# Linear attention with fp32 energies in four row groups, and one mask in four made by ScalarE and GpSimd

## The edit

The energies become fp32 products of 32 rows each: group `g` of four heads lies in rows 32g to 32g+31 of the rotated queries and keys, and its product writes a PSUM bank of its own. Nothing is split or spread, and no transfer places the queries: ScalarE writes four copies of the rotated queries, each scaled per row by a 0/1 column that keeps one head of each group (`part_heads`). Of the four masks of a chunk VectorE makes three; the fourth group's energies are copied by ScalarE and multiplied by the causal mask in place by GpSimd. GpSimd makes cosine and sine products. The state is kept as the three chunk sums, formed one sample ahead, and multiplied with all later queries at once (`carried`). The zeroing of `q_heads` falls away. The order of each engine's step is new.

```diff
@@ TensorE: energies, carried state @@
-                def spread_parts(s, i):
...
-                def energy(s, p, n):
-                    c, g = divmod(n, G0)
-                    if c == 0:
-                        eng.wait_ge(q_placed[g], s * PLACED + PLACED)
-                        eng.wait_ge(emptied[(KS + g) % 2], nth(KS + g, s))
-                    eng.wait_ge(masked_done, s * 16 + max(n - 1, 0))
-                    eng.matmul(ps_e[n % 2][:, :], k_stack[:, p, g, c * P:(c + 1) * P],
-                               q_heads[:, p, g, :, c * P:(c + 1) * P],
-                               start=True, stop=True).then_inc(energy_done, 1)
+                def energy(s, p, c):
+                    if c == 0:
+                        eng.wait_ge(rot_done, 2 * s + 2)
+                        eng.wait_ge(q_heads_done, s + 1)
+                    eng.wait_ge(masked_done, (s * T + c) * BY_VECTOR)
+                    eng.wait_ge(copied_done, s * T + c)
                     for g in range(G0):
+                        rows = slice(32 * g, 32 * g + 32)
+                        eng.matmul(ps_e[g][:, :], kr[p][rows, c * P:(c + 1) * P], q_heads[rows, p, :, c * P:(c + 1) * P],
+                                   start=True, stop=True).then_inc(energy_done, 1)
+                def carried(s, p):
+                    eng.wait_ge(emptied[1], nth(SUMS, s))
+                    eng.wait_ge(gated_done, s)
+                    for c in range(T - 1):
+                        out = slice((c + 1) * P, N)
+                        eng.matmul(ps_o[:, out], state[:, p, c, :], qr[p][:, out], start=(c == 0), stop=False, skip_group_check=True)
@@ TensorE: order of a step, after @@
                 def step(s, front, late, ahead, p):
                     energy(s, p, 0)
                     if front is not None:
+                        turn(front, late)
+                    carried(s, p)
                     if front is not None:
                         project(front, Q)
                         project(front, Q_ROT)
+                    if late is not None:
+                        turn_gated(late, front)
+                    energy(s, p, 1)
                     values(s, p, 0)
...
+                    energy(s, p, 2)
+                    values(s, p, 1)
...
+                    if late is not None:
+                        turn_normed(late)
+                    energy(s, p, 3)
+                    values(s, p, 2)
                     if late is not None:
                         product_out(late)
                     if front is not None:
+                        turn_k(front, 1 - p)
+                    values(s, p, 3)
                     if front is not None:
+                        sums(front, 1 - p)
@@ ScalarE @@
+                def copy_energy(s, c, before):
+                    if c >= 2 or before is not None:
+                        eng.wait_ge(av_done, s * T + c - 1)
+                    n = 4 * c + BY_VECTOR
+                    eng.wait_ge(energy_done, s * 16 + n + 1)
+                    eng.activation(masked[:, n % MASKED, :], ps_e[BY_VECTOR][:, :], ACT.Copy).then_inc(copied_done, 1)
+                def part_heads(s, p, before):
+                    eng.wait_ge(rot_done, 2 * s + 1)
+                    if before is not None:
+                        eng.wait_ge(energy_done, before * 16 + 16)
+                    for j in range(J0):
+                        last = eng.activation(q_heads[:, p, j, :], qr[p][:, :], ACT.Copy, scale=head_of_four[:, j:j + 1])
+                    last.then_inc(q_heads_done, 1)
@@ GpSimd @@
+                def mask_copy(s, c):
+                    eng.wait_ge(copied_done, s * T + c + 1)
+                    rows = masked[:, (4 * c + BY_VECTOR) % MASKED, :].rearrange("p (j n) -> p j n", j=J0)
+                    eng.tensor_tensor(rows, rows, causal[:, :].unsqueeze(1).to_broadcast([P, J0, P]), ALU.mult).then_inc(copy_masked, 1)
+                def step(s, front, late, ahead, p):
+                    if late is not None:
+                        gate_output(late)
+                    mask_copy(s, 0)
+                    if front is not None:
+                        turn_by_position(front, 0)
+                    if late is not None:
+                        late_rstd(late)
+                    mask_copy(s, 1)
+                    if front is not None:
+                        turn_by_position(front, 1)
+                    mask_copy(s, 2)
                     if ahead is not None:
                         norm_rstd(ahead)
+                    if front is not None:
+                        place_values(front, 1 - p)
+                    mask_copy(s, 3)
@@ VectorE @@
+                def masks(s, c, before):
+                    if c >= 2 or before is not None:
+                        eng.wait_ge(av_done, s * T + c - 1)
+                    for g in range(BY_VECTOR):
+                        n = 4 * c + g
+                        eng.wait_ge(energy_done, s * 16 + n + 1)
+                        eng.tensor_tensor(masked[:, n % MASKED, :].rearrange("p (j n) -> p j n", j=J0),
+                                          ps_e[g][:, :].rearrange("p (j n) -> p j n", j=J0),
+                                          causal[:, :].unsqueeze(1).to_broadcast([P, J0, P]), ALU.mult).then_inc(masked_done, 1)
```

More of the change, by code:

```diff
@@ L232, in linear_attention @@
         qr = [m.sb(f"qr{p}", [P, N]) for p in (0, 1)]
[L233 to L237, removed]
+        kr = [m.sb(f"kr{p}", [P, N]) for p in (0, 1)]
+        q_heads = m.sb("q_heads", [P, 2, J0, N])
         k_tok, v_tok = m.sb("k_tok", [P, 2, T, D]), m.sb("v_tok", [P, 2, T, D])
         gate = m.sb("gate", [P, 2, N])
-        MASKED = G0 + 2
+        MASKED = 2 * G0
         masked = m.sb("masked", [P, MASKED, J0 * P])
-        state = m.sb("state", [P, D])
+        state = m.sb("state", [P, 2, T - 1, D])
         gated = m.sb("gated", [P, N])
@@ L246, in linear_attention @@
         var_eps2, rstd2, shift2 = m.sb("var_eps2", [P, T]), m.sb("rstd2", [P, T]), m.sb("shift2", [P, T])
-        on, oT, wo_g = xn, gated, m.sb("wo_g", [P, D])
-        ps_t, ps_e, ps_o, ps_s, ps_y = m.ps("ps_t"), [m.ps("ps_e0"), m.ps("ps_e1")], m.ps("ps_o"), m.ps("ps_s"), m.ps("ps_y")
+        on, oT, wo_g = m.sb("on", [P, T, D]), m.sb("oT", [P, N]), m.sb("wo_g", [P, D])
+        ps_e, ps_o, ps_t = [m.ps(f"ps_e{g}") for g in range(G0)], m.ps("ps_o"), m.ps("ps_t")
+        ps_y = ps_t
         ps_p = [m.ps("ps_p0"), m.ps("ps_p1")]
@@ L281, in _ @@
                     w.load_x(eng, a, k, s)
[L283 to L301, removed]
             @block.gpsimd
@@ L317, in times_cosine @@
                     eng.tensor_tensor(act[name][:, :], act[name][:, :], cos[:, :], ALU.mult).then_inc(cos_done, 1)
[L319 to L323, removed]
+                    eng.wait_ge(emptied[1], nth(2 * i + 1, s))
+                    eng.tensor_tensor(act[name + "_rot"][:, :], act[name + "_rot"][:, :], sin[:, :], ALU.mult).then_inc(sin_done, 1)
                 def place_values(s, p):
@@ L345, in late, with gate_output @@
                     eng.tensor_tensor(rstd2[:, :], var_eps2[:, :], minus_half[:, :], ALU.pow).then_inc(rstd2_done, 1)
+                def gate_output(s):
                     eng.wait_ge(y_done, s)
                     eng.tensor_tensor(wo_g[:, :], wo[:, :], k.gates[:, s, 0, :], ALU.mult).then_inc(wo_g_done, 1)
[L349 to L353, removed]
+                def step(s, front, late, ahead, p):
[10 more added lines that the diff above has]
+                    mask_copy(s, 2)
                     if ahead is not None:
                         norm_rstd(ahead)
+                    if front is not None:
+                        place_values(front, 1 - p)
+                    mask_copy(s, 3)
+                def late(s):
+                    gate_output(s)
+                    late_rstd(s)
                 norm_rstd(0)
-                front(0, 0)
+                turn_by_position(0, 0)
+                turn_by_position(0, 1)
+                place_values(0, 0)
                 norm_rstd(1)
-                w.zero_heads(eng, 1).then_inc(heads_zero, 1)
-                eng.wait_ge(heads_zero, 1)
                 k.sweep(eng)
@@ L373, in _, with turn @@
                 eng.wait_ge(w_ready, 2)
-                def turn(s):
+                def turn(s, late):
                     eng.wait_ge(xn_done, s + 1)
-                    eng.wait_ge(k_tok_done, s)
+                    if late is not None:
+                        eng.wait_ge(x_done, late)
                     for t in range(T):
@@ L419, in sums, with turn_k @@
[L419 to L425, removed]
-                        eng.matmul(ps_o[:, out], state[:, :], qr[p][:, out], start=False, stop=False, skip_group_check=True)
-                    if c < T - 1:
-                        eng.matmul(ps_s[:, 0:D], k_tok[:, p, c, :], v_tok[:, p, c, :], start=(c == 0),
```

(156 more changed lines are left out.)

114 lines of the change are left out of this document (32 added, 82 removed).

## The computation

```python
q = silu(x @ Wq); k = silu(x @ Wk); v = x @ Wv      # split into heads
q = rope(q); k = rope(k)                            # t * cos + rot * sin
energy = einsum('bhnd,bhmd->bhnm', q, k) * tril     # causal mask, no softmax
out = einsum('bhnm,bhmd->bhnd', energy, v)
out = out * sigmoid(x @ Wg1 @ Wg2)
out = layernorm(out) * ln_w + ln_b
return out @ Wo
```

## The kernel as it stood

| | before |
|---|---|
| median time, us | 935.6 |
| profiled execution, us | 936.28 |
| its span, us | 934.4 |
| TensorE (PE) busy, us | 799.5 |
| VectorE (DVE) busy, us | 619.3 |
| ScalarE (ACT) busy, us | 454.8 |
| GpSimd (POOL) busy, us | 449.0 |
| mean granted TensorE clock | 0.93 |
| linear attention: first energies start, last output sum ends | 39.87 and 260.21 us |

### One profiled run, no edit

How to read it: one execution, slowest core, us unless ns; L and a number is a source line. 1 busy time by engine, 2 the same in 40 slices (tenths; PEclk the granted TensorE clock), 3 DMA queues, 4 the chain that set the end, 5 groups by cost and what they waited for, 6 DMA issues and landing times. The chain is left out here.

```text
span 934.4 us, 15172 instructions
## 1 busy us (share of the span) xinstructions
PE 799.5 (86%) x4856; PEld 532.9 (57%) x4856; DVE 619.3 (66%) x1403; ACT 454.8 (49%) x830; POOL 449.0 (48%) x454
## 2 busy tenths in 40 slices
PE   4598888998669988796879899999999999886786
PEld 3355555666458866695445465656565656433676
DVE  2657566776548576583476787878787777706674
ACT  2434444444124365430237475757575757543653
POOL 5634223332124143453008485848484858584343
PEclk9889899999859999997689999999999999987799
DMA  6311111111010000200000000000000000000011
GB/s 201 99 29 39 29 46 45 45 46 46 2 51 1 4 12 1 62 1 26 0 1 1 1 1 2 1 2 0 1 0 1 1 2 1 1 1 1 1 35 58
DMA packets 24664, 20.95 MB, mean 22 GB/s; under 512 B 6338, under 2 KB 19377, under 8 KB 24474
## 3 DMA queue, kind: packets, MB, share of 16 engines
q1 hardware_dynamic: 24218, 20.04, 8.0%
q0 software_dynamic: 384, 0.13, 0.1%
HBM read 9.53 MB, written 2.11 MB: 12 GB/s over the span
## 5 line engine op out<-in xcount | busy, mean ns | idle before, releaser
L1923 DVE TENSOR_REDUCE a_top<-a_ps_m 128x1 f32<-128x512 f32 x256 | 167.0, 667 | 60.7 <-PE a_ps_m L1702 60.1
L1841 ACT ACTIVATE a_expo<-a_ps_s 128x512 f32<-128x512 f32 x256 | 148.7, 604 | 79.7 <-PE a_ps_s L1712 75.4
L1653 POOL TENSOR_TENSOR a_expo_sum<-a_expo_sum,a_expo 128x512 f32<-128x512 f32 x112 | 146.6, 1309 | 19.6 <-ACT a_expo L1841 8.4
L1702 PE MATMUL a_ps_m<-a_key_hi,a_q_hi 128*128 128x512 f32 x256 | 108.9, 429 | 13.1 <-DVE a_top L1923 9.9
L661 DVE TENSOR_TENSOR masked<-ps_e,causal 128x512 f32<-128x512 f32 x128 | 86.1, 684 | 44.3 <-PE ps_e L415 44.1
L1711 PE MATMUL a_ps_s<-a_q_both,a_key_hi 128*128 128x512 f32 x256 | 111.3, 435 | 3.1 <-ACT a_expo L1841 2.7
L1653 POOL TENSOR_TENSOR a_expo_sum<-a_expo 128x512 f32<-128x512 f32 x56 | 71.9, 1284 | 67.3 <-ACT a_expo L1841 67.2
L1712 PE MATMUL a_ps_s<-a_q_hi,a_key_lo 128*128 128x512 f32 x256 | 102.2, 399 | 0.0
L415 PE MATMUL ps_e<-q_heads,k_stack 128*128 128x512 f32 x128 | 62.7, 550 | 25.0 <-DMA q_heads<-q_stack 23.5
L1892 DVE RECIPROCAL a_inverse<-a_total 128x64 f32<-128x64 f32 x128 | 66.5, 533 | 22.9 <-ACT a_total L1830 22.9
L1711 PEld LDWEIGHTS a_ps_s<-a_q_both,a_key_hi 128*128 128x128 f32 x256 | 48.7, 190 | 57.1 <-ACT a_expo L1841 41.8
(11 more groups left out here) (350 smaller groups left out, 1752.1 us busy)
## 6 DMA issues: line engine op xcount, KB each, us to landing
q_heads<-q_stack SPq DMA_DIRECT2D x128, 64.0 KB, 2.0
x<-in_L_attn_x_dram SPq DMA_DIRECT2D x8, 256.0 KB, 2.8
gates<-gate_scratch SPq DMA_DIRECT2D x1, 2048.0 KB, 7.3
out_dram<-x SPq DMA_DIRECT2D x8, 256.0 KB, 2.3
wmod<-in_L_wmod_dram SPq DMA_DIRECT2D x2, 384.0 KB, 3.5
f_wo<-in_L_attn_W_O_dram SPq DMA_DIRECT2D x1, 512.0 KB
z_w<-in_L_ffn_w_dram SPq DMA_DIRECT2D x2, 256.0 KB
cos<-in_cos_dram SPq DMA_DIRECT2D x1, 256.0 KB
```

The lines of the kernel that those rows point to most:

```text
L1653: eng.tensor_tensor(expo_sum[:, h % RING, :], expo[:, h % RING, 0, :] if t == 1 else expo_sum[:, h % RING, :], expo[:, h % RING, t, :], AL ...
L1702: eng.matmul(ps_m[n % 2][:, :], q_hi[:, p, h, t * P:(t + 1) * P], key_hi[:, p, :], start=True, stop=True).then_inc(rough, 1)
L1841: eng.activation(expo[:, h % RING, t, :], ps_s[n % 2][:, :], ACT.Exp, scale=SCALE).then_inc(expo_done, 1)
L1923: eng.tensor_reduce(top[:, n:n + 1], ps_m[n % 2][:, :], AX.X, ALU.max).then_inc(top_done, 1)
```

## On the chip

Faster: a run takes 5.8% less time than it did.

The kernel after takes 881.9 us (881.73 to 884.77), against 936.05 us for the kernel before on the same chip: 54 us less, a ratio of 0.9416, 95% interval 0.9357 to 0.9475.

A forecast was written before the change was run, and what follows sets the result against it. The prediction took the order of waits, with no engine full, to bound the kernel. Seven shorter steps (35 us), missing transfers before the first energy (8) and the last step (4) gave about 47 us: 936 to 889 us, range 868 to 918.

The forecast's parts named there:

- The row groups overlap, 1.1 us a chunk: Energy products: the four row groups run side by side, about 1.1 us a chunk, 4.5 us a sample.
- the way to the other side: Energy products: row groups do not overlap, TensorE needs 28 us a sample, about 942 us; chance of slower 0.06.
- Work of the engines in a step: TensorE 19, VectorE 16, GpSimd 15 us: Per sample after the change: TensorE needs some 19 us, VectorE about 16 us, GpSimd 15 us.
- A step of 22.5 us instead of 27 to 29 us, seven times: 35 us: Linear attention: following the waits, a sample takes about 22.5 us instead of 27 to 29; seven steps give some 35 us.
- 8 us ahead of the first energies, 4 us in the last step: Both ends of the sample sequence: missing transfers ahead of the first energy save 8 us, the last step 4 us.
- The transfers set the pace: Start of a sample: energies wait for placed queries, one group some 2.4 us after the other; VectorE lost 44.1 us waiting.
- VectorE makes twelve masks for sixteen: Masks of a sample: VectorE does twelve instead of sixteen, 8.2 us, about 16 us with its other work.

## Review

### Why the prediction was right, and where its steps missed

The prediction was 889 us in 868 to 918, and 881.9 us was measured. The main cause of the 54 us is that three limits of the step, which is the time from one sample's first query projection to the next, were taken away together. First, the wait for the sixteen transfers that placed the queries: with a quarter of them the kernel before took 915.4 us, 22 us less. Part of that goes with the clock: five of six steps before ran at 0.91 to 0.97, and with a quarter of the transfers five of six ran at full clock. Under that wait lay two limits of nearly the same height: TensorE's queue with the selection products (busy 23.2 of 23.7 us in a step), and the back and forth between energies in two banks and VectorE's masks. Taking the selection products out of the kernel with fewer transfers gave steps of 22.8 to 23.0 us at full clock and, as four of six steps now ran at 0.90 to 0.93, a time of 915.8 us, no gain; cutting the masks to 64 columns with the products kept gave steps of 22.7 to 23.1 us and 909.0 us; doing both gave steps of 20.4 to 21.0 us and 894.8 us (some 3 us of added zeroing are in both of the last). In the linear attention, what is left from there to the kernel after lies ahead of the second projection: from the first to the second it was 24.3 us and is 17.2 us, and the zeroing comes on top. This last part was not run apart.

The change takes away the selection products, and its four energy products of a chunk, which overlap in 1.07 us, go to four banks at once, so that the masks are made while TensorE does other work: there the same cut of the masks, with all of them made by VectorE, left the step as it was, at 20.5 us. Whether the four banks alone do this, or the rest of the new order of each engine too, was not run apart.

Point by point:

- **The row groups overlap, 1.1 us a chunk.** Right: 1.07 us. It is what the change stands on. With all products in one row group a chunk took 3.63 us and the kernel 988.8 us, slower than before; this was the way to the other side that the prediction named, at 942 us with steps of 29 to 30 us, and it was put too low: a step took 31.6 us at a clock of 0.94, and others 37 us at 0.74 to 0.77. The Trainium skill, page "TensorE: Matmul & The Clock Gate", section "Part 3: Packing small matmuls", gives a measured factor of 3.07 for four row tiles of 512 columns; here it is 3.63 / 1.07 = 3.4. The two differ, and for these fp32 products the measured 3.4 holds.
- **Work of the engines in a step: TensorE 19, VectorE 16, GpSimd 15 us.** Right: 19.2, 15.0 to 15.9 and 14.8 to 15.0 us.
- **A step of 22.5 us instead of 27 to 29 us, seven times: 35 us.** That the sum came near is partly luck, as two errors offset each other. The step came out at 21.0 us; the step before was 26.8 us in the mean of six, not 27 to 29 (the one of 28.7 us that the prediction read had its clock at 0.91, and the one at full clock took 24.9 us). Six steps gave 34.6 us, and the stretch from the first energies to the second projection, which stands for the seventh, another 4.1 us (8.15 to 4.02 us).
- **8 us ahead of the first energies, 4 us in the last step.** 6.9 us (39.87 to 33.02 us) and, in the stretch from the eighth projection on, 7.6 us. The term of the last step was too small. That stretch was 53.2 us before and 45.6 us after; with a quarter of the transfers it was 52.0 us, with the masks cut too 48.4 us, with the selection products gone instead 50.2 us, and with both cuts 44.2 us. So both limits count here too, and the masks more than in a step; they count in the new order as well, where cutting them (all made by VectorE) took the stretch from 46.6 to 43.2 us.
- **The transfers set the pace.** Half right, and this is the step that failed as an explanation: the prediction had the wait for transfers as the thing that holds a step, and counted the selection products as work saved. The transfers alone are 22 us, with what the clock gave back. The 44.1 us that VectorE waited for energies were put down to the transfers; with a quarter of the transfers 22.3 us of that wait were still there, from the mutual waiting of products and masks. The granted clock had no term in the sum.
- **VectorE makes twelve masks for sixteen.** Counted as relief, it is none: with all sixteen back on VectorE the kernel took 883.7 us. The Trainium skill, page "TensorEngine Tiling (Array Packing)", section "Performance Considerations", says that after such tiling the copy out of PSUM may become the bottleneck and that ScalarE and VectorE should share it. Here VectorE alone was enough, busy 17.3 of 20.5 us, and the shared masks made the step no shorter (21.0 us).

### What to carry to other kernels

When an engine waits for a transfer, ask what it would wait for next, and whether a second limit stands at the same height: here, at full clock, either of two cuts alone took at most 1.0 us off a step of 23.7 us, and both together 2.6 to 3.4 us. Read the order of products and evictions as a chain of its own: with two banks in turn every product waits for an eviction and every eviction for a product, though neither engine is full (TensorE was busy for 19.1 and VectorE for 18.0 of 23.0 us without the selection products). Take the length of a step from several steps, with the granted clock beside it, and compare steps of the same clock.

### What was not expected of the hardware

A busy TensorE did not keep its clock. With the four 32-row products of each chunk in one row group, one step had TensorE busy for 37.35 of 37.35 us and a mean granted clock of 0.77 (in stretches of 5 us of that kernel it was 0.50, the 1.2 GHz level, with 5.00 of 5.00 us busy). That is the longest of four executions, 1004.2 us; the other three had 0.895 to 0.905 in the mean of the whole kernel, against 0.94 in the kernel after. And the kernel with the products in four row groups was granted 1.00 in five of six steps with 19.2 of 21.0 us busy. The clock was lower with less work too: with a quarter of the transfers and the selection products gone, the steps of 24.4 to 24.5 us had 0.93 and those of 22.8 to 23.0 us had 1.00, where with the products kept five of six had 1.00. In one of the former TensorE was busy for 0.62 of 2.00 us ahead of 2 us at 0.54; in the step before it was busy for 0.52 of 2.00 us, and the clock stayed at 1.00. What made the clock fall in either case was not tried.

Products of 8 columns are not free: with their weight loads and ScalarE's copies between them, sixteen of them held TensorE's queue for 3.5 us, against 4.8 us with 512 columns.
